# A GNN layer with two convolutions: the first pair's far differences and odd taps' sum in front, its conv2 begun with the middle column, and the orders of work rearranged

**Trace summary.** The page is one execution under the profiler, slowest core; times in us unless marked ns, Lnnn a source line. Parts: engine busy times, 40 slices in busy tenths (PEclk is TensorE's granted clock), DMA queues, the critical chain, the costliest instruction groups (busy, mean ns, idle before and its releaser), DMA issues.

```text
span 328.9 us, 5594 instructions
## 1 busy us (share of the span) xinstructions
PE 322.4 (98%) x1931; PEld 283.0 (86%) x1931; DVE 248.8 (76%) x479; ACT 212.2 (65%) x389; POOL 175.6 (53%) x245
## 2 busy tenths in 40 slices
PE   9999999999999999999999999999999999999993
PEld 7887789998899988998889988999889998899883
DVE  1789789768787679777797777976878767977655
ACT  4668476683777638674686746777376764947553
POOL 4364540879038870488507982187903887043415
PEclk9999999999999999999999999999999999999998
DMA  6802061343003430054101540033300422001001
GB/s 212 332 0 74 1 239 83 113 146 130 0 0 131 129 130 0 0 180 145 62 1 33 193 160 0 2 128 131 128 3 0 137 70 114 2 1 34 1 32 64
DMA packets 11819, 27.42 MB, mean 83 GB/s; under 512 B 912, under 2 KB 9232, under 8 KB 9744
## 3 DMA queue, kind: packets, MB, share of 16 engines
q1 hardware_dynamic: 11504, 27.01, 23.4%
q10 hardware_dynamic: 288, 0.07, 0.1%
HBM read 22.88 MB, written 4.19 MB: 82 GB/s over the span
## 4 chain that ended last, share of the span: by engine, by line
PE 97%; issue 1%; ACT 1%; DVE 0%; POOLq 0%; POOL 0%; DVEq 0%
PE ps_ac L516 6%; PE ps_ac L514 6%; PE ps_ac L515 6%; PE ps_b L516 5%; PE ps_b L514 5%; PE ps_b L515 5%; PE ps_acc L514 5%; PE ps_dist L589 5%; PE ps_acc L515 5%; PE ps_acc L516 5%; PE ps_ma L514 4%; PE ps_ma L516 4%; PE ps_ma L515 4%; PE ps_misc L563 4%; PE ps_misc L514 4%; PE ps_misc L516 4%
## 5 line engine op out<-in xcount | busy, mean ns | idle before, releaser
L1015 ACT ACTIVATE ps_dist<-ps_dist 128x512 f32<-128x512 f32 x64 | 37.2, 589 | 20.9 <-PE ps_dist L589 20.8
L1717 POOL TENSOR_TENSOR att_lo<-att,att_hi 128x512 fp32r<-128x512 f32 x28 | 35.9, 1293 | 24.4 <-ACT att_hi L1023 24.4
L1710 POOL TENSOR_TENSOR x_lo<-x,x_hi 128x512 fp32r<-128x512 f32 x10 | 13.1, 1315 | 52.4 <-ACT x_hi L939 52.4
L516 PE MATMUL ps_ac<-ph_hi,w_lo 128*128 128x256 f32 x119 | 33.8, 284 | 0.0
L514 PE MATMUL ps_ac<-ph_hi,w_hi 128*128 128x256 f32 x119 | 33.8, 284 | 0.0
L515 PE MATMUL ps_ac<-ph_lo,w_hi 128*128 128x256 f32 x119 | 33.7, 284 | 0.0
L514 PE MATMUL ps_b<-ph_hi,w_hi 128*128 128x256 f32 x100 | 28.7, 287 | 0.0
L516 PE MATMUL ps_b<-ph_hi,w_lo 128*128 128x256 f32 x100 | 28.3, 283 | 0.0
L515 PE MATMUL ps_b<-ph_lo,w_hi 128*128 128x256 f32 x100 | 28.2, 282 | 0.0
L1023 ACT ACTIVATE att_hi<-ps_dist 128x512 fp32r<-128x512 f32 x28 | 16.7, 596 | 15.1 <-DVE ps_dist L1306 15.1
L1313 DVE TENSOR_TENSOR att_lo<-ps_dist,att_hi 128x512 fp32r<-128x512 f32 x28 | 19.3, 690 | 8.6 <-ACT att_hi L1023 8.0
(11 more groups left out here) (311 smaller groups left out, 1083.8 us busy)
## 6 DMA issues: line engine op xcount, KB each, us to landing
mask<-in_maskT SPq DMA_DIRECT2D x16, 1024.0 KB, 4.9
out_dram<-staged SPq DMA_DIRECT2D x15, 256.0 KB, 2.2
x<-in_xT SPq DMA_DIRECT2D x5, 512.0 KB, 4.2
staged<-in_xT SPq DMA_DIRECT2D x2, 512.0 KB, 4.7
staged<-in_conv SPq DMA_DIRECT2D x1, 576.0 KB, 6.9
staged<-in_gate SPq DMA_DIRECT2D x1, 576.0 KB, 3.7
x<-in_xT SPq DMA_DIRECT2D x2, 256.0 KB, 3.6
staged<-in_conv SPq DMA_DIRECT2D x1, 512.0 KB, 5.9
```

The costliest lines, as they stand in the source:

```text
L516: return nc.tensor.matmul(dst, lhs_lo, rhs_hi, start=False, stop=stop)
L1015: nc.scalar.activation(ps_dist[:, c % 2, :], ps_dist[:, c % 2, :], ACT.Exp, scale=-1.0).then_inc(kern_made, 1)
L1710: tt(two(x_lo[:, p % 2, cols(h)]), by_phase(nodes(p, h)), two(x_hi[:, p % 2, cols(h)].bitcast(F32)), ALU.subtract).then_inc(x_lo_made, 1)
L1717: tt(att_lo[:, k, :], att[:, c // 2 % 2, :], att_hi[:, k, :].bitcast(F32), ALU.subtract).then_inc(even_att_lo_made, 1)
```

**Starting point.**

| quantity | value |
| --- | --- |
| time, median of 3 | 330.22 us (330.21 to 330.42) |
| the profiled execution's own time | 330.65 us |
| its span in the profile | 328.9 us |
| TensorE busy | 322.4 us, 98% |
| VectorE busy | 248.8 us, 76% |
| ScalarE busy | 212.2 us, 65% |
| GpSimd busy | 175.6 us, 53% |
| TensorE in the chain that ended last | 97% |
| mean granted clock | 0.996 |

**Reference program.**

```python
# x: (16, 512, 128), mask: (16, 512, 512); d = 128
xc = transpose(x, (0, 2, 1))
h = relu(bn1(conv1d(xc, conv1_w)))                  # 1 tap
h = bn2(conv1d(h, conv2_w, pad=8))                  # 17 taps
x_conv = transpose(relu(h + xc), (0, 2, 1))
s = x @ w_se.T + b_se                               # 3 coordinates a node
dist = sq[:, :, None] + sq[:, None, :] - 2 * s @ s.T
A = exp(-dist) * mask
msg = relu(x @ w_msg.T + b_msg)
x_nmp = A @ msg
# a GRU cell: input [x_conv, x_nmp], state x
r, z = sigmoid(gi_r + gh_r), sigmoid(gi_z + gh_z)
y = (1 - z) * tanh(gi_n + r * gh_n) + z * x
out = layernorm(x + y)
```

**Change tried.** It makes no new operation and takes away one thing: warm(5), a set of dummy matmuls between the first messages and conv2. warm(2) is added ahead of the first conv1, and end_turn_y(0) gains one wait. All else is order. In the first pair VectorE makes the near and far differences, then the odd taps' sum (MC), then outer, A1, A2, i89, MA and i56, and takes the messages after them; TensorE begins conv2 with conv_mc; GpSimd has lo_x(1, 0) ahead of make_rows(0). The lists of the middle pairs and of the last one are rearranged on all four engines. The diff's core:

```diff
@@ -807,6 +807,7 @@
...
+                    pe.wait_ge(gh_n_made, half(LAST, 1))
                 else:
                     pe.wait_ge(reset_made, half(LAST, 1))
...
@@ -828,34 +829,34 @@
             warm(8)
+            warm(2)
             first_conv1(0)
             first_conv1(1)
             messages(0, 0)
             messages(0, 1)
-            warm(5)
+            conv_mc(0)
             conv_a1(0)
             conv_a2(0)
             conv_ma(0)
-            conv_mc(0)
+            conv1(1, 0)
             turn_rows(0)
             conv_c1(0)
-            conv1(1, 0)
+            conv_c2(0)
             kernel_chunk(0, 0)
             kernel_chunk(0, 1)
-            conv_c2(0)
+            conv1(1, 1)
+            conv_mb(0)
+            messages(1, 0)
             kernel_chunk(0, 2)
-            conv1(1, 1)
             kernel_chunk(0, 3)
             neighbours(0, 0)
             kernel_chunk(0, 4)
             kernel_chunk(0, 5)
-            messages(1, 0)
-            conv_mb(0)
             conv_b1(0)
             kernel_chunk(0, 6)
-            conv_b2(0)
             messages(1, 1)
             kernel_chunk(0, 7)
+            conv_b2(0)
             neighbours(0, 1)
             gates(0, 0)
             turn_rows(1)
@@ -863,22 +864,22 @@
 
             for p in range(1, LAST):
                 kernel_chunk(p, 0)
+                turn_y(p - 1, 0)
                 kernel_chunk(p, 1)
                 conv_a1(p)
+                kernel_chunk(p, 2)
                 conv_a2(p)
-                kernel_chunk(p, 2)
-                turn_y(p - 1, 0)
                 conv_ma(p)
+                kernel_chunk(p, 3)
+                kernel_chunk(p, 4)
                 conv_mc(p)
-                kernel_chunk(p, 3)
+                conv_mb(p)
+                conv_c1(p)
                 conv1(p + 1, 0)
-                conv_mb(p)
-                kernel_chunk(p, 4)
-                conv_c1(p)
                 kernel_chunk(p, 5)
                 conv_c2(p)
+                kernel_chunk(p, 6)
                 turn_y(p - 1, 1)
-                kernel_chunk(p, 6)
                 conv1(p + 1, 1)
                 conv_b1(p)
...
@@ -1107,130 +1108,130 @@
...
             act.dma_start(vec[:, :], vec_in).then_inc(vec_loaded, 16)
             load_table()
+            take_x(0, 0)
             hi_weights("conv1")
-            take_x(0, 0)
             take_h1(0, 0)
             take_h1(0, 1)
+            hi_weights("C1")
+            take_x(0, 1)
+            hi_weights("B1")
+            hi_weights("C2")
+            take_x(1, 0)
+            take_x(1, 1)
+            hi_phases(0, 2)
+            hi_msg(0, 0)
+            hi_msg(0, 1)
+            hi_weights("A1")
+            main_conv(0)
+            lhs(0)
+            first_rhs()
+            hi_weights("MB")
+            take_h1(1, 0)
+            kernel_exp(0, 0)
+            take_h1(1, 1)
             hi_weights("B2")
-            hi_msg(0, 0)
-            hi_weights("A2")
-            hi_weights("C1")
-            hi_weights("C2")
-            hi_weights("B1")
-            take_x(0, 1)
-            take_x(1, 0)
-            hi_weights("A1")
-            take_x(1, 1)
-            main_conv(0)
-            first_rhs()
-            lhs(0)
-            kernel_exp(0, 0)
-            take_h1(1, 0)
...
@@ -1549,141 +1550,141 @@
             variances()
             bn_constants()
             lo_weights("conv1")
+            first_near()
+            first_far()
             sum_weights("MC")
-            first_near()
+            first_outer()
             sum_weights("A1")
+            sum_weights("A2")
+            first_i89()
+            sum_weights("MA")
+            first_i56()
             take_msg(0, 0)
-            sum_weights("A2")
             take_msg(0, 1)
-            first_far()
             hi_coord(0)
-            sum_weights("MA")
-            first_outer()
-            first_i89()
+            lo_weights("A1")
             take_a(0)
-            first_i56()
+            sum_weights("MB")
+            lo_phases(0, 2)
+            lo_weights("MB")
+            lo_weights("C1")
             lo_weights("C2")
-            lo_weights("A1")
             lo_weights("B1")
             mask_kernel(0, 0)
             mask_kernel(0, 1)
-            sum_weights("MB")
+            lo_x0(0)
             mask_kernel(0, 2)
             mask_kernel(0, 3)
-            lo_weights("MB")
-            lo_weights("C1")
-            lo_phases(0, 2)
             lo_weights("B2")
             take_c(0)
+            sum_conv(0, 0)
+            take_msg(1, 0)
             mask_kernel(0, 4)
-            sum_conv(0, 0)
             mask_kernel(0, 5)
-            lo_x0(0)
-            take_msg(1, 0)
+            gate_biases()
+            lo_phases(1, 0)
             lo_nmp(0, 0)
-            lo_conv(0, 0)
+            take_b(0)
             mask_kernel(0, 6)
...
@@ -1833,15 +1834,15 @@
...
             pool.memset(dist_rhs[:, :].bitcast(F32), 0.0).then_inc(dist_zeroed, 1)
+            lo_x(1, 0)
             make_rows(0)
-            lo_x(1, 0)
             lo_x(1, 1)
+            differences_near(1)
             add_x(0, 0)
-            differences_near(1)
+            lo_weights("ihx")
+            add_x(0, 1)
+            lo_weights("hh")
             differences_far(1)
-            lo_weights("hh")
-            add_x(0, 1)
-            lo_weights("ihx")
             lo_weights("ihn")
             make_rows(1)
```

More of the change, by code:

```diff
@@ L895, in _ @@
             kernel_chunk(LAST, 1)
+            turn_y(LAST - 1, 0)
             conv_a1(LAST)
-            turn_y(LAST - 1, 0)
+            kernel_chunk(LAST, 2)
             conv_a2(LAST)
             conv_ma(LAST)
-            kernel_chunk(LAST, 2)
             conv_mc(LAST)
@@ L903, in _ @@
             kernel_chunk(LAST, 3)
+            kernel_chunk(LAST, 4)
             conv_c2(LAST)
-            kernel_chunk(LAST, 4)
             conv_mb(LAST)
@@ L908, in _ @@
             kernel_chunk(LAST, 5)
+            kernel_chunk(LAST, 6)
             conv_b2(LAST)
-            kernel_chunk(LAST, 6)
             neighbours(LAST, 0)
+            last_gh(0)
             turn_y(LAST - 1, 1)
-            last_gh(0)
+            kernel_chunk(LAST, 7)
             last_gh(1)
+            last_gi(0)
             last_r(0)
-            kernel_chunk(LAST, 7)
-            last_gi(0)
             neighbours(LAST, 1)
@@ L1129, in _ @@
+            take_h1(1, 1)
+            hi_weights("B2")
             kernel_exp(0, 1)
-            hi_phases(0, 2)
             kernel_exp(0, 2)
             kernel_exp(0, 3)
[L1133 to L1143, removed]
             hi_weights("hh")
@@ L1145, in _ @@
             hi_weights("ihn")
+            hi_weights("ihx")
+            kernel_exp(0, 4)
+            hi_conv(0, 0)
+            kernel_exp(0, 5)
+            hi_phases(1, 0)
+            hi_nmp(0, 0)
+            hi_weights("A2")
             kernel_exp(0, 6)
             kernel_exp(0, 7)
-            hi_nmp(0, 1)
+            hi_weights("MA")
             four_times()
             hi_msg(1, 0)
+            hi_nmp(0, 1)
+            take_gh(0, 0)
             hi_conv(0, 1)
-            take_gh(0, 0)
+            hi_weights("MC")
@@ L1153, in _ @@
             gate_r(0, 0)
+            hi_msg(1, 1)
+            gate_z(0, 0)
+            candidate(0, 0)
+            take_gh(0, 1)
             hi_phases(1, 1)
-            gate_z(0, 0)
-            hi_msg(1, 1)
-            candidate(0, 0)
+            hi_phases(1, 2)
             lhs(1)
-            hi_phases(1, 2)
             gate_r(0, 1)
-            take_gh(0, 1)
             for p in range(1, LAST):
                 kernel_exp(p, 0)
+                gate_z(p - 1, 1)
                 kernel_exp(p, 1)
-                gate_z(p - 1, 1)
+                take_x(p + 1, 0)
+                kernel_exp(p, 2)
@@ L1169, in _ @@
                 candidate(p - 1, 1)
-                take_x(p + 1, 0)
+                take_x(p + 1, 1)
                 main_conv(p)
-                kernel_exp(p, 2)
                 kernel_exp(p, 3)
-                take_x(p + 1, 1)
                 hi_att(p, 2)
+                kernel_exp(p, 4)
                 hi_att(p, 3)
+                hi_att(p, 4)
+                kernel_exp(p, 5)
                 take_h1(p + 1, 0)
-                kernel_exp(p, 4)
-                kernel_exp(p, 5)
-                hi_att(p, 4)
+                kernel_exp(p, 6)
                 normalise(p - 1, 0)
-                kernel_exp(p, 6)
+                hi_phases(p + 1, 0)
                 hi_att(p, 5)
@@ L1185, in _ @@
                 normalise(p - 1, 1)
-                hi_conv(p, 0)
-                hi_nmp(p, 0)
                 hi_att(p, 6)
                 kernel_exp(p, 7)
+                hi_nmp(p, 0)
                 hi_att(p, 7)
+                hi_conv(p, 0)
                 hi_nmp(p, 1)
                 take_gh(p, 0)
-                hi_phases(p + 1, 0)
+                hi_msg(p + 1, 0)
+                hi_msg(p + 1, 1)
```

(121 more changed lines are left out.)

**After the run.** The kernel now needs 1.0% more time.

The changed kernel takes 333.8 us (333.53 to 334.09 over 4 runs) against 330.27 us, a ratio of 1.0105 with a 95% interval of 1.0092 to 1.0117: about 3.5 us slower.

What follows compares the result with a forecast made beforehand. The prediction took TensorE to bound the kernel, with gains only before the first pair's conv2. It summed 330.2 - 1.0 = 329.2 us, the net gain expected between 0.7 and 1.3 us, with a range of 328.2 to 330.5 us.

Steps and rivals of the forecast that it cites:

- What bounds the kernel: Middle pairs: TensorE is busy all 40.00 us of a 40 us stretch, so reordering gains nothing, perhaps adds small waits.
- The front: Before the first pair's conv2: near and far done first, MC's sum ends near 9.3 us, conv_mc starts 1.1 to 1.2 us sooner.
- the term of 1.0 us: Whole kernel: the net gain taken off 330.2 us, expected to stay between 0.7 and 1.3 us.
- What is given back at the rows: First pair: messages taken after i56, so rows begin 2 us later, take about 3.4 us, ready near 18.5 us.
- The wait of 0.4 us forecast ahead of the transposes: First pair: transposes, behind conv1(1, 0), could run near 18.0 us but rows are ready near 18.5: about 0.4 us wait.
- The step that failed: After the first pair's rows: VectorE has a full list up to 40 us, yet the net stays 0.7 to 1.3 us.
- The other side: Middle pairs: turn_y waits 0.3 us for take_gh in each of seven pairs, 2.1 us, giving 331.3 us; slower: 0.17.

Runs made afterwards that it cites:

- the front alone: Kernel before with only the front's order on VectorE and TensorE changed, ScalarE's copies following, no warm(2), GpSimd's list as before: 329.8 us against 330.24 us, ratio 0.9988.

**Why the prediction was wrong.**

The prediction was 329.2 us, a gain of 1.0 us; the measurement is 333.8 us, a loss of 3.5 us.

**Main cause.** VectorE and GpSimd held each other up in the first pair. The new order puts four low parts of weights of VectorE beside GpSimd's near differences and add_x, and VectorE's gate_biases and lo_phases(1, 0) beside GpSimd's far differences. The first four took 4.75 us in place of 2.50, the other two, sum_bias and the low part of the phases, 1.28 and 2.12 us in place of 0.15 and 0.98. Behind them stand the first masks and the low part of the first neighbours' sum. TensorE's listed waits for those are 0.9 and 1.6 us; by the starts of its matmuls the delay is 3.2 us at the second neighbours' sum. With GpSimd made to wait by semaphore until VectorE was past these calls, and no call moved, the changed kernel took 332.01 us with the wait at the far differences alone and 330.66 us with one at the near differences too: 3.1 of the 3.5 us.

The Trainium skill, SBUF — State Buffer, section "SBUF: two separate sides", says that VectorE and GpSimd share one pair of SBUF ports under an exclusive lock, held for a whole instruction; among VectorE's operations it names those with two SBUF inputs, against a GpSimd operation that reads SBUF. The trace agrees: sum_bias, with two SBUF inputs of 128x2, ended 0.03 us after GpSimd's subtraction, while the low part of the neighbours' sum, with one input in PSUM, took its usual 0.68 us beside GpSimd's work at 37.98 us.

**What bounds the kernel.** The prediction said that TensorE bounds it, and that reordering the middle pairs can only keep the pace or add small waits. That held: nothing was gained there, and a period of a middle pair became 0.085 us longer, although a 40 us stretch is as full after as before.

**The front.** It was forecast to bring conv2 forward by 1.1 to 1.2 us, with a net of 0.7 to 1.3 us. In the changed kernel conv_mc started at 9.86 us, 0.6 us ahead of the old start, because VectorE ended the odd taps' sum only at 9.07 + 0.69 = 9.76 us: the two conv1 results, and with them the near and far differences, came later than reckoned. The first conv1 started at 5.17 us in place of 4.34, behind the added dummy matmuls, for which the prediction has no term; and its length differed between executions, so that conv_mc started between 9.39 and 10.05 us in the four traces with these dummies. With the front alone the kernel took 329.8 us against 330.24 us, a gain of 0.4 us (0.77 us by the traces, at the second pair's transposes). The direction was right, the term of 1.0 us too large by the times.

**What is given back at the rows.** The rows were forecast for 18.5 us, and they were ready at 17.74 + 0.69 = 18.43 us, with the transposes at 18.48 us. That was luck, as two errors cancelled: GpSimd began them at 15.99 us and not near 15, since it made a low part of x first, and they took 2.44 us and not 3.4. The wait of 0.4 us forecast ahead of the transposes was nearly nothing: the matmul before them started at 18.18 us, 0.30 us sooner, where its neighbours are 0.23 us apart.

**The step that failed.** The prediction says that VectorE "has a full list up to 40 us" and keeps the net at 0.7 to 1.3 us all the same. It put nothing for that list, and did not ask what GpSimd does beside it. With GpSimd held back at two places, 3.1 us came back. The trace of the kernel before held the warning: three low parts of weights beside GpSimd's add_x took 3.12 us, while two of the same form took 1.28 us with GpSimd idle.

```profile
19.39 3.12 DVE L1471 TENSOR_TENSOR w_lo<-staged,w_hi 128x512 fp32r<-128x512 f32 x3
...
26.34 1.28 DVE L1471 TENSOR_TENSOR w_lo<-staged,w_hi 128x512 fp32r<-128x512 f32 x2
...
18.86 1.76 POOL L1727 TENSOR_TENSOR conv_part<-x,a_part 128x512 f32<-128x512 f32 x1
```

**The other side.** The way to a slower kernel that it named, a wait of 0.3 us behind turn_y in each of seven pairs, did not occur: TensorE has no listed wait there. The kernel with the first pair's change alone, and the middle and last pairs as before, took 333.19 us, so the first pair carries most of the loss. The new middle order does cost something: in the four traces that have it a middle period is 38.97 to 38.99 us, in the three with the old order 38.89, which makes 0.5 to 0.6 us over six periods, and the last pair adds about 0.2 us. These account for most of the 0.86 us by which the changed kernel with both of GpSimd's waits (330.66 us) stays behind the front alone (329.8 us). Which of the moved calls makes the period longer stays open.

**What to carry to other kernels.**

An order of calls for VectorE and GpSimd is one schedule, not two: before a call that works in SBUF alone is moved ahead of a result that TensorE waits for, look at what GpSimd has in the same microseconds. A stretched duration in a row marked busy can be such a wait, and no view of waits shows it; compare the mean of the same form elsewhere in the trace. The cheapest test, and here nearly the whole cure, is a semaphore wait on the engine with slack, with no call moved.

**What the runs showed of the hardware.**

What VectorE loses beside GpSimd did not go with the size of its own operation: an addition of 128x2 elements lost 1.1 us, as did a subtraction of 128x792. Both had started just after a subtraction of GpSimd of about 1.3 us, and the small one ended with it. A copy of 128x48 elements from SBUF to SBUF, with one input only, took 1.22 us in place of 0.19 when it started just after an instruction of GpSimd; in the kernel with the first pair's change alone it started 0.04 us before that instruction and took 0.19 us. GpSimd pays too: its third subtraction took 1.93 us beside VectorE's, against 1.32 us of the first.

TensorE's early matmuls are slow although the granted clock is listed as 1.00, its upper level of 2.4 GHz, from the start. In the kernel before, the 16 dummy matmuls at the start spread over 3.75 us and the 10 later ones over 1.28 us:

```profile
0.77 3.75 PE L546 MATMUL ps_ma<-const-float32-0.0 128*128 128x128 f32 x16 [0.77 <-PEq L1911]
```

The first conv1 took 1.10 to 1.91 us in the traces, the second one 1.02 us in all but that of the kernel with both of GpSimd's waits and no added dummies, where it took 1.29. The added dummies put the first conv1's start off by 0.85 us. What that costs the kernel is not shown: with them it took 330.66 us, without them 330.54.
